# Projection weights in contiguous pieces, and seven weight casts moved from the first projection group to the expert stage

## The edit

The host hands over Wk and Wugg re-ordered, so that the 1024 x 256 piece that one `load_half` brings is one run of 8 KB for each partition, instead of eight runs of 1 KB; a strip is two such pieces, where it was eight runs of 2 KB. The matmul's column arithmetic follows. GpSimd asks for the first three pieces only when the third tile of x has landed. Seven casts leave the first group (29 to 22). One is now issued between the projections and the blocks, and blocks 1 to 4 have 4, 4, 4 and 3 casts instead of 2, 3, 2 and 2.

```diff
@@ -145,8 +145,8 @@
     ls_in = nc.dram_tensor("ls_scale", [512], F32, kind="ExternalInput").ap()
     rs_in = nc.dram_tensor("rs_scale", [512], F32, kind="ExternalInput").ap()
     sp_in = nc.dram_tensor("split_scale", [D], F32, kind="ExternalInput").ap()
-    wk_in = nc.dram_tensor("Wk", [D, STN], F32, kind="ExternalInput").ap()
-    wugg_in = nc.dram_tensor("Wugg", [D, 3 * STN], F32, kind="ExternalInput").ap()
+    wk_in = nc.dram_tensor("Wk", [8, 128, KC * 256], F32, kind="ExternalInput").ap()
+    wugg_in = nc.dram_tensor("Wugg", [3, 8, 128, KC * 256], F32, kind="ExternalInput").ap()
     wout_in = nc.dram_tensor("Wout", [STN, D], F32, kind="ExternalInput").ap()
     wr_in = nc.dram_tensor("Wr", [D, NE], F32, kind="ExternalInput").ap()
     br_in = nc.dram_tensor("br", [NE], F32, kind="ExternalInput").ap()
@@ -166,8 +166,6 @@
     x_t = x_in.rearrange("(t p) d -> t p d", p=128)
     y_t = y_out[0:S].rearrange("(t p) d -> t p d", p=128)
     xn2_t = sxn2.rearrange("(t p) d -> t p d", p=128)
-    wk_p = wk_in.rearrange("(k p) c -> p k c", p=128)
-    wugg_p = wugg_in.rearrange("(k p) (w jc) -> p k w jc", p=128, w=3)
     wout_p = wout_in.rearrange("(k p) c -> p k c", p=128)
     w1_p = w1_in.rearrange("e (k p) c -> e p k c", p=128)
     w2_p = w2_in.rearrange("e (g j p) (h c) -> e h g p j c", j=8, p=128, c=512)
@@ -492,18 +490,17 @@
             slot_end = gp.to_reg(NSLOT - 1)
             group_end = {t: gp.to_reg(NSLOT // t - 1) for t in (4, 2)} | {1: slot_end}
 
-            def wstrip(w, lo, n):
-
-                return wk_p[:, :, lo:lo + n] if w == 0 else wugg_p[:, :, {1: 1, 2: 0, 3: 2}[w], lo:lo + n]
+            def wpair(w):
+
+                return wk_in if w == 0 else wugg_in[{1: 1, 2: 0, 3: 2}[w]]
 
             def load_strip(r, jq, w):
 
-                gp.dma_start(out=wa[:, 4 * r + w, :].rearrange("p (k c) -> p k c", k=KC),
-                             in_=wstrip(w, 512 * jq, 512)).then_inc(sem[f"l_w{r}{w}"], 16)
+                gp.dma_start(out=wa[:, 4 * r + w, :].rearrange("p (q c) -> p q c", q=2),
+                             in_=wpair(w)[2 * jq:2 * jq + 2].rearrange("q p c -> p q c")).then_inc(sem[f"l_w{r}{w}"], 16)
 
             def load_half(r, h, w):
-                gp.dma_start(out=wa[:, 4 * r + w, :].rearrange("p (k c) -> p k c", k=KC)[:, :, 256 * h:256 * h + 256],
-                             in_=wstrip(w, 512 * r + 256 * h, 256)
+                gp.dma_start(out=wa[:, 4 * r + w, 2048 * h:2048 * h + 2048], in_=wpair(w)[2 * r + h]
                              ).then_inc(sem[("l_wh", "l_w0", "l_w1", "l_wq")[2 * r + h] + str(w)], 16)
 
             def ln1_roots(c):
@@ -586,6 +583,7 @@
             own.inc(gp.memset(half[:, 0:12], 0.5), "g_own")
             own.inc(gp.memset(half[:, 12:16], -0.5), "g_own")
             own.wait()
+            gp.wait_ge(sem["l_x2"], 16)
             for w in range(3):
                 load_half(0, 0, w)
             iota(eio[:], [[1, NE]], 0)
@@ -623,7 +621,7 @@
                     gp.wait_ge(sem["p_a"], 4 * (i + 1))
                     for w in range(4):
                         load_strip(0, 3, w)
-                if i >= 12 and i < 60 and (i % 8 in (1, 4, 6) or i in (15, 18, 19, 23, 26, 27, 35, 43, 50, 51, 58)):
+                if 12 <= i < 58 and (i % 8 in (1, 4, 6) or i in (15, 19, 27, 35)):
                     gp.wait_ge(sem["v_o"], i + 1)
                     conv(gp, n_conv)
                     n_conv += 1
@@ -654,7 +652,7 @@
                         gp.wait_ge(sem["v_o"], i + 1)
                         conv(gp, n_conv)
                         n_conv += 1
-            assert n_conv == 55
+            assert n_conv == 48
             ln2_roots(NT - 5)
             gp.wait_ge(sem["v_o"], len(UNITS))
             gather_x(1)
@@ -681,6 +679,8 @@
             gp.wait_ge(sem["st_tb"], 16 * 8 * 4)
             gather_tab(2)
             gather_tab(3)
+            conv(gp, n_conv)
+            n_conv += 1
             for i in range(2):
                 gp.wait_ge(sem[f"st_h{i}"], 16 * NT // 2)
             for i in range(4):
@@ -688,7 +688,7 @@
 
             quiet = [b == 0 or PT[b] < 4 for b in range(NP)]
             tabs = 4
-            casts = {1: 2, 2: 3, 3: 2, 4: 2}
+            casts = {1: 4, 2: 4, 3: 4, 4: 3}
             for b in range(1, NP):
                 if quiet[b] and b < NP - 1:
                     continue
@@ -1246,7 +1246,7 @@
                         name, n = landed_weights(i)
                         pe.wait_ge(sem[f"{name}{w}"], n)
                     for kc in range(KC):
-                        col = kc * 512 + (j % 4) * 128
+                        col = j % 4 // 2 * 2048 + kc * 256 + j % 2 * 128
                         p = pe.matmul(pb[q % 6][:, 0:512], lhsT=wa[:, 4 * r + w, col:col + 128],
                                       rhs=xnT[:, c % 2, kc, :], start=(kc == 0), stop=(kc == KC - 1))
                     p.then_inc(sem["p_a"], 1)
@@ -1453,6 +1453,10 @@
     }
     weights = {k: np.ascontiguousarray(np.asarray(v, dtype=np.float32))
                for k, v in weights.items()}
+    weights["Wk"] = np.ascontiguousarray(
+        weights["Wk"].reshape(KC, 128, 8, 256).transpose(2, 1, 0, 3)).reshape(8, 128, KC * 256)
+    weights["Wugg"] = np.ascontiguousarray(
+        weights["Wugg"].reshape(KC, 128, 3, 8, 256).transpose(2, 3, 1, 0, 4)).reshape(3, 8, 128, KC * 256)
 
     nc = _get_program()
     in_maps = []
```

## What the kernel has to compute

```python
# sub-layer 1, on LayerNorm(x)
xn = concat(rmsnorm(xl, ls_scale), rmsnorm(xr, rs_scale)) * split_scale
K = sigmoid(xn @ Wk)                                  # Wk: 1024 x 2048
u, g_in, g_out = split(xn @ Wugg, 3)                  # Wugg: 1024 x 6144
u = u * sigmoid(g_in) * (1 - K)
a = K shifted by one token, first one 1
h_t = a_t * h_(t-1) + u_t                             # associative scan over tokens
x = x + (h * sigmoid(g_out)) @ Wout + LayerNorm(x)    # Wout: 2048 x 1024
# sub-layer 2, on LayerNorm(x): 4 experts, the 2 best of each token
h = gelu(x @ W1[e] + b1[e])                           # W1: 4 x 1024 x 4096
y = h @ W2[e] + b2[e]                                 # W2: 4 x 4096 x 1024
x = x + sum over the 2 best experts of y * weight
```

## Baseline

| | us |
|---|---|
| median of 3 runs | 3096.25 |
| lowest, highest | 3093.39, 3236.35 |
| profiled execution's own time | 3096.54 |
| its span, slowest core (core 4) | 3095.0 |
| spans, cores 0 to 7 | 3076.5, 3092.4, 3075.2, 3089.1, 3095.0, 3075.9, 3092.2, 3074.6 |
| granted clock, cores 0 to 7 | 0.994, 0.991, 0.996, 0.992, 0.991, 0.996, 0.993, 0.996 |
| TensorE matmul busy | 3006.0 (97%) |
| VectorE, ScalarE, GpSimd busy | 983.3, 743.2, 438.2 |

### Its profile

The page is one execution under the profiler, slowest core; times in us unless marked ns, Lnnn a source line. Parts: engine busy times, 40 slices in busy tenths (PEclk is TensorE's granted clock), DMA queues, the critical chain, the costliest instruction groups (busy, mean ns, idle before and its releaser), DMA issues.

```text
span 3095.0 us, 41640 instructions; the slowest of 8 cores (3074.6 to 3095.0 us)
## 1 busy us (share of the span) xinstructions
PE 3006.0 (97%) x15347; PEld 1463.5 (47%) x15626; DVE 983.3 (32%) x1836; ACT 743.2 (24%) x1326; POOL 438.2 (14%) x473
## 2 busy tenths in 40 slices
PE   5999998799999999999999999999999999999999
PEld 2444444344444444444444446454645464544445
DVE  5676655366667666120100101010101010110100
ACT  1333332132233223121122121212121212122111
POOL 3111110002222313211111010101010101011001
PEclk9999999799999999999999999999999999999999
DMA  9999899969999997978887767779787977796555
GB/s 185 159 158 149 134 143 179 144 118 141 138 142 125 151 175 240 181 195 218 203 203 216 193 181 262 215 242 292 262 215 241 293 261 216 247 294 194 163 177 136
DMA packets 192967, 602.10 MB, mean 195 GB/s; under 512 B 18208, under 2 KB 108592, under 8 KB 146416
## 3 DMA queue, kind: packets, MB, share of 16 engines
q1 hardware_dynamic: 71856, 433.18, 45.4%
q0 software_dynamic: 111648, 140.93, 34.5%
q10 hardware_dynamic: 9248, 25.18, 3.3%
HBM read 609.63 MB, written 144.44 MB: 244 GB/s over the span
## 4 chain that ended last, share of the span: by engine, by line
PE 93%; issue 4%; DMA 2%; DVE 0%; POOL 0%; another core or an unknown queue 0%; ACT 0%; SPq 0%; DVEq 0%; POOLq 0%; ACTq 0%
PE pb L1381 30%; PE pb L1415 30%; PE pb L1250 25%; PE pb L1284 7%; DMA wa<-Wugg 2%; PE pb L1308 1%; PE pb L1211 0%; DMA xl<-x_in 0%; DVE ut L822 0%; DVE kh L825 0%; POOL y_out L575 0%; POOL wa L501 0%; POOL yy L511 0%; ACT xnT L1103 0%
## 5 line engine op out<-in xcount | busy, mean ns | idle before, releaser
L1250 PE MATMUL pb<-xnT,wa 128*128 128x512 bf16 x4006 | 900.4, 383 | 49.0 <-DMA wa<-Wk 18.5
L1381 PE MATMUL pb<-xT,wa 128*128 128x512 bf16 (+2 forms) x5299 | 927.9, 335 | 4.1
L1415 PE MATMUL pb<-wa,h 128*128 128x512 bf16 x4194 | 925.4, 379 | 5.0
L1197 ACT ACTIVATE h<-pb,b1c 128x512 bf16<-128x512 f32 (+2 forms) x672 | 388.3, 600 | 1454.9 <-PE pb L1381 1450.3
L1381 PEld LDWEIGHTS pb<-xT,wa 128*128 128x128 bf16 x5376 | 493.8, 98 | 435.7 <-issue 0.3
L1415 PEld LDWEIGHTS pb<-wa,h 128*128 128x128 bf16 x4288 | 418.6, 98 | 499.6
L1250 PEld LDWEIGHTS pb<-xnT,wa 128*128 128x128 bf16 x4096 | 401.8, 99 | 533.6 <-issue 63.9
L978 DVE COPY xT<-pb 128x1024 bf16<-128x1024 bf16 x67 | 42.2, 684 | 1060.1 <-PE pb L1308 1060.0
L551 POOL DMA_INDIRECT xg<-sxn,gidx x67 | 69.5, 1038 | 894.1 <-PE pb L1415 464.0
L825 DVE TENSOR_TENSOR_SCAN kh<-kh,carry,ut 128x512 f32<-128x512 f32 x128 | 164.3, 1284 | 13.3
L1118 ACT ACTIVATE gob<-pb 128x512 bf16<-128x512 f32 x128 | 76.5, 598 | 379.0 <-PE pb L1250 370.4
(11 more groups left out here) (179 smaller groups left out, 1015.7 us busy)
## 6 DMA issues: line engine op xcount, KB each, us to landing
wa<-sW SPq DMA_DIRECT2D x336, 1024.0 KB, 7.3
sW<-W POOLq DMA_DIRECT2D x64, 1024.0 KB, 44.5
xl<-x_in SPq DMA_DIRECT2D x32, 512.0 KB, 11.1
xr<-x_in SPq DMA_DIRECT2D x32, 512.0 KB, 12.3
y_out<-xr ACTq DMA_DIRECT2D x32, 512.0 KB, 9.6
b2b<-b SPq DMA_DIRECT2D x21, 512.0 KB
sxn<-xnT SPq DMA_DIRECT2D x8, 1024.0 KB, 16.2
souts<-ost SPq DMA_DIRECT2D x8, 1024.0 KB, 16.2
```

Source lines behind the costliest of these rows:

```text
L1197: op(ac.activation(h1[:, j, 0:n], pb[bank][:, cols], AF.Gelu, bias=b1c[:, b % 2, j:j + 1]), "a_ge", wait=False)
L1250: p = pe.matmul(pb[q % 6][:, 0:512], lhsT=wa[:, 4 * r + w, col:col + 128], rhs=xnT[:, c % 2, kc, :], start=(kc == 0), stop=(kc == KC - 1))
L1381: i = pe.matmul(pb[bank][:, cols], lhsT=wa[:, sl_, col:col + 128], rhs=xT[:, kc, 0:n], start=(kc == 0), stop=(kc == KC - 1))
L1415: i = pe.matmul(pb[to + m][:, 0:512], lhsT=h1[:, j, m * 128:(m + 1) * 128], rhs=wa[:, sl_, jj * 512:(jj + 1) * 512], start=(j == 0), stop= ...
```

## On the chip

The edit saved 1.4% of the run time.

The changed kernel took 3051.51 us (median of four; lowest 3050.56), the kernel before 3097.06 us in the same series: a ratio of 0.9856, 95% interval 0.9833 to 0.9878. The forecast was 3056 us, range 3044 to 3076. The profiled execution took 3051.68 us; its slowest core (core 7) spans 3050.1 us, and all eight end between 3043.2 and 3050.1 us, where they were spread from 3074.6 to 3095.0 us.

What follows compares the result with a forecast made beforehand. The tensor engine is busy 97%, so only gaps and half clock can give time: 41 us on the slowest core. The last core sets the end: core 7 at about 3054 us, perhaps 3 us of expert-stage waits; forecast 3056, range 3044 to 3076.

Steps and rivals of the forecast that it cites:

- The stall at the group boundary: Slowest core, boundary of the two projection groups: waits for the last strips and half clock, 33 us, nearly all to go.
- the longer runs help there: At the group boundary: seven casts fewer and 8 KB runs instead of 1 or 2 KB clear the backlog, nearly all 33 us.
- On the slowest core there are two: Two gaps to gain from: the projection-group boundary, 33 us, and the 8.43 us wait for the fourth first piece; 41 us.
- The start: Wait of 8.43 us for the fourth first piece at 42.52 us: some 5 us earlier, and 3 us of clock with it.
- the longer runs bring the gain at the start: At the start: longer runs bring the fourth first piece some 5 us earlier, and 3 us of clock with it.
- asking later for the first pieces stays hidden: At the start: asking for the first pieces about 8 us later should stay hidden before 27 us.
- core 7, the first to end before the change, sets the end at 3054 us: The last core sets the end; core 7, ending at 3074.6 us with only 9.4 us of first-strip wait, drops to about 3054.
- The expert stage: Seven casts move there; at 0.08 DMA share each, four a block give 0.96: tight, perhaps 3 us of waits.

## Review

### Why the prediction was nearly right, and where it was not

The measured time, 3051.5 us against 3097.1 before, came in the main from one cause: in its first 64 units the kernel put more 1 MB casts on GpSimd's DMA queue than the queue finished, and everything later on that queue or on GpSimd came late. The DMA engines were full (a share of 1.04 from 400 to 480 us on core 4), and the first strip needed behind the casts took 73.0 us from issue to landing. With the casts moved alone, and nothing else changed, that strip took 10.7 us and the kernel 3056.0 to 3060.5 us: by its ratio of 0.9871 (0.9850 to 0.9893), 40 of the 45.5 us. With the re-ordered matrices alone it took 3104.8 and 3106.2 us. The rest, some 5 us, came mostly at the start: with casts moved and matrices re-ordered, but the first pieces asked for at once, a core's span was 3052.0 us in the mean, no less than with the casts alone (3051.5 us); with the pieces held back until the third tile of x had landed it was 3046.6 us.

- **The stall at the group boundary, said to be 33 us: right.** On core 4, 18.46 + 3.13 + 2.24 + 2.85 + 0.22 us of idling and some 6.6 us of half clock (28 matmuls, 0.45 instead of 0.21 us), 33.5 us, and it went entirely.
- **That the longer runs help there: wrong.** The forecast named both fewer casts and 8 KB runs as what clears the backlog. The runs alone left the first strip landing at 557.66 us, after 21.14 us of waiting, though GpSimd had issued all four strips 73 us earlier. The matrices' own transfer was not the limit there, as the first strip landed in 10.7 us in its old 2 KB runs and in 11.1 us in 8 KB runs once seven casts were gone (core 4); the casts ahead of it were. (The forecast also put four of the moved casts in the last 16 units. It is three, at units 50, 51 and 58; the fourth sat at unit 43.)
- **"On the slowest core there are two" gaps: wrong, there were three.** Near 350 us GpSimd could not get casts out for 57.80 us, so the square roots for a later chunk came 13.51 us late to VectorE, and TensorE waited 5.01 us and then ran slower: core 4 gained 40.6 us from the start of its third unit (unit 2) to its first output projection, and less the 33.5 at the boundary this leaves 7.1 us. The wait stood in TensorE's list of waits as VectorE's (6.7 us in two waits on core 4); it was not followed back. With only the four late casts moved the kernel kept just this stall and took 3064.6 and 3067.4 us.
- **The start, said to be 8 us (the fourth first piece 5 us earlier, 3 us of clock with it): mis-sized.** It gave 4.9 us on core 4, -4.1 us on core 7, and 3.3 us in the mean of the eight (unit 2 starts at 50.1 instead of 53.4 us). On core 4 the matmuls on that piece start 4.3 us earlier, but the clock gave back only some 0.6 us (the 32 matmuls there take 9.44 instead of 10.00 us). A gap read from one core was taken for the gap of the kernel; before the change the cores lay 10.4 us apart at this point.
- **That the longer runs bring the gain at the start, and that asking later for the first pieces stays hidden: half right.** In the changed kernel with the first pieces asked for at once no core waited for the fourth piece any more, but for x: on core 4 the fourth x tile was worked on at 16.17 us instead of 11.93, and unit 2 started at 52.4 us in the mean (cores 4 to 7; 52.9 us on the eight cores with the re-ordered matrices alone) instead of 50.1. So the later request stayed hidden (on core 4 the first projection matmul starts at 26.22 instead of 27.06 us) and was itself what made the gain. The Trainium skill, page "DMA: Bandwidth & Descriptors", section "Queues, rings and completion order", says that each DMA engine takes turns between its queues a packet at a time; larger packets on one queue would then take more from the other. The direction agrees with the 16.17 us; no run here shows the turns themselves.
- **That core 7, the first to end before the change, sets the end at 3054 us: 3.9 us too high, and near by luck.** Core 7 ended at 3050.1 us, 24.5 us earlier, where the forecast counted 20.6. The boundary gave it 20.1 us (9.43 + 2.07 + 3.20 + 1.63 us of idling and some 3.8 us of slower matmuls), the stall near 350 us, which the forecast did not have, 8.5 us more, and the start took 4.1 us back. From the start of unit 2 on, seven of the eight cores now take the same time (510.54 us to the first output projection, about 2486.3 us from there), so the end, 3043.2 to 3050.1 us, is set by the core that starts unit 2 last (53.26 us, core 7), and not by who had the least to gain before.
- **The expert stage: DMA share said to reach 0.96 with four casts, perhaps 3 us of waits.** It is 0.96 to 0.99, and the wait is nil in the profile of the changed kernel (2486.4 us from the first output projection on, 2486.1 before); a wait for a gather, 3.1 us on one core with the casts moved alone and 1.3 us on one with the whole change but the first pieces asked for at once, is all that the traces show of it. In the four blocks that took the casts a 1 MB weight piece took 12.8 us (median) from issue to landing instead of 7.4. The ring of 12 slots is three quarters of a block's 16 pieces, by an estimate some 80 us of a 109 us block, and that is probably why the full DMA did not become a wait; no run with a smaller ring shows it.

A lower clock was part of every gap: on core 4 the granted clock was 0.80 in the mean from 24 to 57.8 us, 0.93 from 350 to 375 us, and 0.50 from 552 to 573 us, after 18.46 us of idling; matmuls there took 0.45 us apiece instead of 0.21. The Trainium skill, page "TensorE: Matmul & The Clock Gate", section "Part 1: The HAM clock gate", reports that in three measured kernels the gate stood at half or at full rate only; the 0.50 of that last stretch agrees.

One thing stays open: why the re-ordered matrices alone made the kernel some 8 us slower than before. The trace says where (from the start of unit 2 to the first output projection, 560.24 us against 551.13 on core 4 and 554.1 against 544.2 in the mean of the eight, in the same two stalls), not why the same 29 casts left a larger backlog.

### What to carry to other kernels

A queue on which a load waits for what was put there before it (here 73 instead of 11 us) is a stage of its own: count what is put on it against what it finishes, and look at what has to come through it at a fixed time. Optional work (here, casts that nobody needs for hundreds of microseconds) goes behind such loads, or into a stage with a deep buffer, even one whose DMA is nearly full. And follow each wait of the main engine back to its first cause on every core: one backlog can appear as a DMA wait in one place and as a VectorE wait in another.

### What the runs showed of the hardware

- GpSimd itself stops when its queue is behind: 57.80 us near 350 us and 66.63 us near 548 us in the kernel before, with nothing else to wait for in the trace. With seven casts fewer the same spot near 345 us shows 10.22 us. How far the queue is behind is not all that decides: with the re-ordered matrices alone GpSimd issued the four strips without such a stop, and the first still landed 75.7 us later.
- Longer runs on GpSimd's queue cost SyncE's loads: with 8 KB instead of 1 KB runs, and both asked for together, the fourth x tile of 0.5 MB came into use 3.4 us later on core 4, and over all cores at 14.3 to 17.4 us instead of 11.3 to 13.2.
- A cast of 2 MB to 1 MB, memory to memory, has no fixed price in DMA share. Before, a block of 109 us with three casts had 0.88 and one with none 0.65: 8 us of all 16 engines for each cast, by that estimate. After, with the engines nearly full, the four blocks' shares sum to 3.91 instead of 3.20 for some six casts more: about 13 us each.
- A DMA share of 0.96 to 0.99 over four blocks of 109 us cost TensorE nothing on core 4 of the changed kernel, though a 1 MB weight piece took 12.8 us to land there instead of 7.4.
